# First transposes in halves, fillers of zeros moved, and two heads in 32 rows from batch 4 on, in a fused attention and feed-forward kernel

## The chip, the cores and the metric

The kernel runs on one core of a Trainium2 chip. The metric is device microseconds of one execution of the program. Engines: PE is TensorE, DVE is VectorE, ACT is ScalarE, POOL is GpSimd, SP is SyncE, which here only issues DMAs. "SPq" and "ACTq" are DMAs issued by SyncE and ScalarE.

## The reference

Inputs are `x` (16 batches x 128 rows x 256) and a context (16 x 128 x 64). 16 query heads of width 16 share 4 groups of keys and values, which are the context itself. Then comes a feed-forward layer with 4-bit fake quantisation.

```
q = layernorm(x) -> (b, g, h, s, d)      4 groups g, 4 heads h per group, d = 16
k = v = context  -> (b, g, t, d)
scores = einsum('bghsd,bgtd->bghst', q, k) / sqrt(16)
out = einsum('bghst,bgtd->bghsd', softmax(scores), v)
x = x + out @ Wc.T + bc
y = fake_quant(layernorm(x), s1, -8, 7)
h = fake_quant(relu(y @ W1q.T + b1q), s2, 0, 15)
x = x + h @ W2q.T + b2q
```

## The kernel before

The work goes batch by batch, in periods p = 0 to 15 written out by hand for every engine; semaphores are waited for by hand as well. In period p the kernel computes the maxima of the scores of batch p, the exponents of batch p - 2, and attention (`attend`) and projection (`project`) of batch p - 3. From period 8 on the feed-forward layer runs between them.

*A batch's way.* Statistics of X (`stats1` on VectorE for batches 0 to 3, sums on ScalarE later), the root on GpSimd (`rstd1`, `root1`), and the normalised queries Q (`norm1`: VectorE for batches 0 and 1, GpSimd later). TensorE transposes Q into the bank P_QT (`q_turn`), ScalarE copies that to QT (`q_out`), and TensorE computes scores of two key groups at a time into P_S (`maxima(p, j)`, j = 0, 1). VectorE reduces those to the negated row maxima NMAX (`row_max`), transposes them (`turn_max`), and SyncE's `maxima` writes them by four small DMAs (NMT to QT) into row 16 of each block of 32 rows of QT. The keys have a row of ones there, so the scores of the second pass (`exponents`) come out with the maximum subtracted. ScalarE takes the exponential (`exps`) into PR. `attend` multiplies by V; VectorE's `divide` (four instructions AS, RSUM, ON, ONT) divides by the sums; `project` multiplies by Wc.

*Two layouts of the heads.* The array has four blocks of 32 rows, one for each key group; a head takes 16 of its 32. In the plain layout each of the 4 heads of a group is a 128x128 transpose of its own and a multiplication of 128 columns. In the paired layout (`PAIRED`, line 23: from batch 8 on) two heads share 32 rows: two transposes, one copy of 256 columns, and multiplications `s_max_pair` by keys KP laid twice, block diagonally, over 256 columns. For the exponents the second head of each pair has to stand in rows 0 to 15, so SyncE's `shift(b)` copies it there by four DMAs of 16 KB (QT to QT). The queue of SyncE holds, in period p, `shift(p + 1)`, `maxima(p)`, and then loads (`loads(p)`). `maxima(b)` first waits until the shift of the same batch has landed. KP comes in chunks, by `load_pairs`.

*Order around the change.* In periods 2 to 5 the maxima of half j = 0 stand ahead of the exponents, elsewhere behind them (`scores`). The two use different blocks of rows. `zeros` (`IDLES`, line 185) are multiplications of zeros, 512 columns each, into a bank that nobody reads then. Ten of them stand ahead of the first transposes.

## Time and profile before

| | |
|---|---|
| median of 3 runs | 132.05 us (131.98 to 132.24) |
| the profiled execution | 132.95 us |
| its span, first to last instruction | 131.1 us |
| PE busy | 121.9 us, 93% of the span |
| DVE busy | 108.1 us, 82% |
| POOL, ACT busy | 91.7 and 89.3 us |
| granted TensorE clock | full in all 40 slices |
| DMA | 10.82 MB, busy share 0.74 up to 17.7 us and 0.06 between 50.5 and 76 us |

A busy share is an average over stretches that have different limits. The chain of work that ended last is followed back from the last instruction, at each step to what released it. A timeline gives each row as start, duration, engine, line, operation, written tile <- read tiles, shapes and count; in brackets stands how long the engine had been idle before it and what ended that. An fp32 multiplication has two records (so 8 calls are 16 records), a transpose one.

### The profile page before, as it was taken

Reading aid. Unit: us, or ns where it says so; the run is one execution under the profiler, and the core shown is the slowest. Engines: PE = TensorE matmul, PEld = TensorE weight load, DVE = VectorE, ACT = ScalarE, POOL = GpSimd, SP = SyncE. Lnnn points to the kernel's source line nnn. Section 1 sums busy time; section 2 is a strip of 40 time slices with the busy share of each in tenths; the row PEclk is TensorE's granted clock in tenths of the full one; section 3 lists DMA queues with packets and bytes.
Section 4 is the critical chain, followed back from the end, with each engine's and each line's share of the span. In section 5 each row is a group of like instructions: output and inputs, shape, how many; then the busy total and the mean of one; then the engine's idle time right before and its main releaser. Section 6 shows DMA issues by size and latency. Waiting matters only on the chain.

```text
span 131.1 us, 3224 instructions
## 1 busy us (share of the span) xinstructions
PE 121.9 (93%) x1020; PEld 71.0 (54%) x1020; DVE 108.1 (82%) x227; ACT 89.3 (68%) x162; POOL 91.7 (70%) x203
## 2 busy tenths in 40 slices
PE   7999799999978989998999899999999999999990
PEld 2377363647555845543554647374645334788670
DVE  4388897999797998969999999899999769868342
ACT  4142469586989969877789337566579977557960
POOL 3559595998576889898888898987464703889200
PEclk9999999999999999999999999999999999999999
DMA  3887868235040432000000011010111010022213
GB/s 95 239 311 276 253 193 282 78 49 172 5 157 13 155 81 91 13 15 12 16 8 19 10 23 43 23 48 20 43 23 42 3 45 0 0 86 79 98 64 120
DMA packets 9888, 10.82 MB, mean 83 GB/s; under 512 B 3728, under 2 KB 7568, under 8 KB 9872
## 3 DMA queue, kind: packets, MB, share of 16 engines
q1 hardware_dynamic: 7692, 8.13, 20.6%
q10 hardware_dynamic: 2180, 2.50, 6.5%
q8 instruction: 8, 0.13, 0.4%
q14 instruction: 8, 0.07, 0.2%
HBM read 7.87 MB, written 2.10 MB: 76 GB/s over the span
## 4 chain that ended last, share of the span: by engine, by line
PE 72%; DVE 11%; SPq 4%; issue 4%; DMA 3%; ACT 2%; DVEq 0%; ACTq 0%
PE P_S L836 13%; PE P_PJ L912 9%; PE P_AT L902 9%; PE P_S L824 7%; PE P_H L949 7%; PE P_S L959 5%; PE P_AT L959 4%; PE P_S L830 4%; DVE NMAX L528 4%; PE P_QT L949 4%; PE P_PJ L996 3%; DMA QT<-NMT 3%; PE P_QT L819 3%; SPq L320 2%; SPq L280 2%
## 5 line engine op out<-in xcount | busy, mean ns | idle before, releaser
L528 DVE TENSOR_REDUCE NMAX<-P_S 128x8 f32<-128x1024 f32 x32 | 38.7, 1210 | 5.0 <-PE P_S L824 2.9
L670 ACT ACTIVATE PR<-P_S 128x1024 f32<-128x1024 f32 x32 | 32.5, 1021 | 14.9 <-PE P_S L836 14.7
L836 PE MATMUL P_S<-QT,KT 32*128 32x512 f32 x128 | 33.8, 638 | 2.8 <-DVE NMAX L528 1.8
L714 ACT ACTIVATE HF<-P_H,B,SC 128x512 uint16<-128x512 f32 (+1 forms) x24 | 16.9, 706 | 9.0 <-PE P_H L949 8.5
L824 PE MATMUL P_S<-KT,QT 32*128 32x128 f32 x256 | 18.6, 282 | 0.5 <-ACT QT L676 0.5
L912 PE MATMUL P_PJ<-WCT,ONT 128*128 128x256 f32 x64 | 17.2, 391 | 1.0 <-DVE ONT L569 0.9
L830 PE MATMUL P_S<-KP,QT 32*128 32x256 f32 x128 | 18.1, 400 | 0.0
L824 PEld LDWEIGHTS P_S<-KT,QT 32*128 32x128 f32 x256 | 15.6, 186 | 4.0 <-issue 2.0
L902 PE MATMUL P_AT<-PR,V 128*32 128x512 f32 x128 | 17.0, 604 | 0.1
L836 PEld LDWEIGHTS P_S<-QT,KT 32*128 32x128 f32 x128 | 9.2, 183 | 13.2 <-issue 11.4
L418 POOL TENSOR_SCALAR VE<-MV,SC 128x1 f32<-128x1 f32 x16 | 5.1, 322 | 12.3 <-DVE MV L554 11.1
L559 DVE STREAM_TRANSPOSE AS<-P_AT 128x512 f32<-128x512 f32 x16 | 11.3, 709 | 2.7 <-PE P_AT L902 2.6
L912 PEld LDWEIGHTS P_PJ<-WCT,ONT 128*128 128x128 f32 x64 | 11.0, 190 | 3.6 <-DVE ONT L569 2.0
L949 PE MATMUL P_H<-YT,W1T 128*128 128x512 bf16 (+1 forms) x48 | 12.6, 345 | 0.1
L578 DVE TENSOR_SCALAR HM<-HF 128x1024 bf16<-128x1024 uint16 (+2 forms) x21 | 9.4, 454 | 4.0 <-issue 2.0
L408 POOL TENSOR_TENSOR X<-X,COR 128x256 f32<-128x256 f32 x16 | 11.8, 758 | 0.1
L830 PEld LDWEIGHTS P_S<-KP,QT 32*128 32x128 f32 x128 | 11.1, 184 | 0.7
L468 POOL TENSOR_TENSOR X<-X,BC 128x256 f32<-128x256 f32 x16 | 11.3, 735 | 0.0
L714 ACT ACTIVATE HF<-P_QT,B,SC 128x256 uint16<-128x256 f32 (+1 forms) x15 | 9.9, 659 | 0.8 <-PE P_QT L949 0.8
L676 ACT COPY QT<-P_QT 128x512 f32<-128x512 f32 x8 | 4.7, 584 | 8.4 <-PE P_QT L819 8.4
L435 POOL TENSOR_SCALAR YA<-X,NM,RQ 128x256 f32<-128x256 f32 x16 | 9.1, 570 | 1.7
L424 POOL TENSOR_TENSOR RQ<-VE,HALF 128x1 f32<-128x1 f32 x16 | 9.7, 605 | 0.2
(106 smaller groups left out, 214.6 us busy)
## 6 DMA issues: line engine op xcount, KB each, us to landing
out_x<-X SPq DMA_DIRECT2D x16, 128.0 KB, 1.9
X<-in_x SPq DMA_DIRECT2D x3, 512.0 KB, 5.6
W1R<-in_w1t ACTq DMA_DIRECT2D x2, 512.0 KB, 6.3
W2R<-in_w2t ACTq DMA_DIRECT2D x2, 512.0 KB, 4.7
KP<-in_kp SPq DMA_DIRECT2D x2, 512.0 KB, 3.9
QT<-NMT SPq DMA_DIRECT2D x63, 2.0 KB
V<-in_v SPq DMA_DIRECT2D x2, 256.0 KB, 4.5
KT<-in_kt SPq DMA_DIRECT2D x1, 512.0 KB, 4.2
```

The costliest lines, as they stand in the source:

```text
L408: pool.tensor_tensor(X1[:, b, :], X1[:, b, :], COR[:, :], ALU.add).then_inc(xc_done, 1)
L468: pool.tensor_tensor(X1[:, b, :], X[:, b, :], BC[:, :], ALU.add).then_inc(xb_done, 1)
L528: vec.tensor_reduce(NMAX[:, b % 2, 2 * HG * j:2 * HG * (j + 1)].rearrange("p (g h) -> p g h", h=HG), P_S[:, 2 * j:2 * j + 2, :].rearrange( ...
L670: sc.activation(PR[:, b % 2, 2 * j:2 * j + 2, :], P_S[:, 2 * j:2 * j + 2, :], ACT.Exp).then_inc(pr_done, 1)
L714: sc.activation(HF[:, i % 4, 0:size(i // NF) * S], h_bank(i), ACT.Relu, bias=B12[:, f:f + 1], scale=SC[:, CH:CH + 1]).then_inc(relu_done, 1)
L824: return mm(P_S[:, g, hh * S:(hh + 1) * S], QT[rows, b % RING, hh, :], KT[rows, b, :], start=True, stop=True, tile_position=(32 * g, 0))
L830: return mm(P_S[:, g, 2 * j * S:2 * (j + 1) * S], QT[rows, b % RING, 2 * j, :], KP[rows, b - PAIRED, :, :].rearrange("p h t -> p (h t)"), ...
L836: return mm(P_S[:, g, :], KT[rows, b, :], QT[rows, b % RING, :, :].rearrange("p h s -> p (h s)"), start=True, stop=True, tile_position=(32 ...
L902: last = mm(P_AT[32 * g:32 * (g + 1), :], V1[:, b, g, :], PR[:, b % 2, g, :], start=True, stop=True, tile_position=(0, 32 * g))
L912: last = mm(P_PJ[:, D:2 * D], ONT[:, b % 2, j, :], WCT[:, j, :], start=(j == 0), stop=(j == DH - 1))
L949: last = mm(h_bank(i), W1T[:, j, f * 128:(f + 1) * 128], YT[:, place, j, at], start=(j == 0), stop=(j == DH - 1))
L959: last = mm(o_bank(k), HM[:, place, f, a:a + S], W2T[:, f, :], start=(f == 0), stop=(f == NF - 1))
```

## The change

- `PAIRED` is 4 in place of 8: batches 4 to 7 have the paired layout. KP has 12 batches in place of 8, and comes in three chunks: (4, 8) in period 1, (8, 12) in period 4, (12, 16) in period 6.
- The transposes of batch 0 (`first_q_turn`) go half into P_QT, half into P_AT, each half with its semaphore, and ScalarE copies the halves one after the other (`first_q_out`). TensorE's first scores wait for the first copy, and the third head's for the second.
- `first_variance`: VectorE, not GpSimd, adds epsilon and multiplies for batch 0.
- VectorE computes the statistics of batches 2 and 3 ahead of `norm1(1)`, and sets NMAX to zero ahead of all statistics.
- Zeros: nine for ten at the start, none after the first transposes, none at the end of period 0, and five new ones in period 2, between the maxima and the exponents.

```diff
-    PAIRED = 8
+    PAIRED = 4
...
-        IDLES = {0: (0, 2), 1: (0, 3), 2: (2, 2), 3: (2, 1), 4: (2, 0)}
+        IDLES = {1: (0, 3), 2: (2, 2), 3: (2, 1), 4: (2, 0)}
...
                 if p == 1:
                     load_k(2)
                     load_x(5)
+                    load_pairs(0, PAIRED, 8)
...
                 if p == 4:
-                    load_pairs(0, PAIRED, 12)
+                    load_pairs(1, 8, 12)
...
                 if p == 6:
-                    load_pairs(1, 12, NB)
+                    load_pairs(2, 12, NB)
...
+            def first_variance():
+                dve.wait_ge(mv1_done, 1)
+                vec.tensor_scalar(VE1[:, 0:1], MV1[:, 0:1, 1], EPS, float(HD), ALU.add, ALU.mult).then_inc(ve0_done, 1)
...
+            vec.memset(NMAX[:, :, :], 0.0).then_inc(pads_ready, 1)
             stats1(0, 1)
+            first_variance()
             norm1(0)
             stats1(1, 2)
+            stats1(2, 4)
             norm1(1)
-            vec.memset(NMAX[:, :, :], 0.0).then_inc(pads_ready, 1)
-            stats1(2, 4)
...
+            def first_q_out():
+
+                act.wait_ge(qt0_done, 1)
+                sc.copy(QT[:, 0, 0:2, :], P_QT[:, 0:2 * S].rearrange("p (h s) -> p h s", h=2)).then_inc(qts0_done, 1)
+                act.wait_ge(qt_done, 1)
+                sc.copy(QT[:, 0, 2:4, :], P_AT[:, 0:2 * S].rearrange("p (h s) -> p h s", h=2)).then_inc(qts_done, 1)
...
+            def first_q_turn():
+
+                pe.wait_ge(q_done, 1)
+                for hh in (0, 1):
+                    last = tr(P_QT[:, hh * S:(hh + 1) * S], Q[:, 0, hh, :, :].rearrange("p g d -> p (g d)"), IDF[:, :])
+                last.then_inc(qt0_done, 1)
+                for hh in (2, 3):
+                    last = tr(P_AT[:, (hh - 2) * S:(hh - 1) * S], Q[:, 0, hh, :, :].rearrange("p g d -> p (g d)"), IDF[:, :])
+                last.then_inc(qt_done, 1)
...
                 if j == 0 and 2 <= p < 6:
                     maxima(p, j)
+                    if p == 2:
+
+                        for _ in range(5):
+                            zeros(P_H)
                     exponents(p, j)
...
                         for hh in range(HG):
+                            if p == 0 and j == 0 and hh == 2:
+                                pe.wait_ge(qts_done, 1)
...
-            for _ in range(10):
+            for _ in range(9):
                 zeros(P_PJ)
             pe.wait_ge(idents_ready, 2)
             pe.wait_ge(pads_ready, 1)
-            q_turn(0)
-            for _ in range(2):
-                zeros(P_PJ)
+            first_q_turn()
```

TensorE up to period 2, before. IDLE marks the zeros, `P_QT<-IDF,Q` transposes, `P_S<-KT,QT` maxima, `P_S<-QT,KT` exponents:

```order
L996 MATMUL P_PJ<-IDLE 128x512 x10
L819 MATMUL P_QT<-IDF,Q 128x128 x4
L996 MATMUL P_PJ<-IDLE 128x512 x2
L824 MATMUL P_S<-KT,QT 128x128 x8
L819 MATMUL P_QT<-IDF,Q 128x128 x4
L824 MATMUL P_S<-KT,QT 128x128 x8
L996 MATMUL P_H<-IDLE 128x512 x2
L824 MATMUL P_S<-KT,QT 128x128 x8
L819 MATMUL P_QT<-IDF,Q 128x128 x4
L824 MATMUL P_S<-KT,QT 128x128 x8
L996 MATMUL P_H<-IDLE 128x512 x3
L824 MATMUL P_S<-KT,QT 128x128 x8
```

The same place in the changed kernel:

```order
L1036 MATMUL P_PJ<-IDLE 128x512 x9
L847 MATMUL P_QT<-IDF,Q 128x128 x2
L850 MATMUL P_AT<-IDF,Q 128x128 x2
L855 MATMUL P_S<-KT,QT 128x128 x8
L840 MATMUL P_QT<-IDF,Q 128x128 x4
L855 MATMUL P_S<-KT,QT 128x128 x16
L840 MATMUL P_QT<-IDF,Q 128x128 x4
L855 MATMUL P_S<-KT,QT 128x128 x8
L1036 MATMUL P_H<-IDLE 128x512 x3
L855 MATMUL P_S<-KT,QT 128x128 x8
L1036 MATMUL P_H<-IDLE 128x512 x5
L867 MATMUL P_S<-QT,KT 128x512 x2
```

The first transposes are in two pieces, five zeros are gone ahead of batch 1's scores, and five stand ahead of the first exponents.

TensorE in periods 4 and 5, before (`P_AT<-PR,V` is `attend`, `P_PJ<-WCT,ONT` is `project`):

```order
L824 MATMUL P_S<-KT,QT 128x128 x8
L836 MATMUL P_S<-QT,KT 128x512 x2
L902 MATMUL P_AT<-PR,V 32x512 x4
L996 MATMUL P_H<-IDLE 128x512 x2
L1022 MATMUL P_H<-IDF,AMX 128x128
L836 MATMUL P_S<-QT,KT 128x512 x2
L824 MATMUL P_S<-KT,QT 128x128 x8
L819 MATMUL P_QT<-IDF,Q 128x128 x4
L912 MATMUL P_PJ<-WCT,ONT 128x256 x2
L824 MATMUL P_S<-KT,QT 128x128 x8
L836 MATMUL P_S<-QT,KT 128x512 x2
```

The same place in the changed kernel:

```order
L861 MATMUL P_S<-KP,QT 128x256 x4
L867 MATMUL P_S<-QT,KT 128x512 x2
L942 MATMUL P_AT<-PR,V 32x512 x4
L1036 MATMUL P_H<-IDLE 128x512 x2
L1060 MATMUL P_H<-IDF,AMX 128x128
L867 MATMUL P_S<-QT,KT 128x512 x2
L861 MATMUL P_S<-KP,QT 128x256 x4
L840 MATMUL P_QT<-IDF,Q 128x128 x2
L952 MATMUL P_PJ<-WCT,ONT 128x256 x2
L861 MATMUL P_S<-KP,QT 128x256 x4
L867 MATMUL P_S<-QT,KT 128x512 x2
```

Eight multiplications of 128 columns have become four of 256, and four transposes two; the order is the same.

SyncE's queue from period 3 to 5, before:

```order
L270 DMA V<-in_v 128x512
L320 DMA QT<-NMT 4x4x32 x4
L266 DMA KT<-in_kt 128x1024
L320 DMA QT<-NMT 4x4x32 x4
L273 DMA KP<-in_kp 128x1024
L320 DMA QT<-NMT 4x4x32 x4
L270 DMA V<-in_v 128x1024
```

The same place in the changed kernel:

```order
L272 DMA V<-in_v 128x512
L282 DMA QT<-QT 16x2x128 x4
L323 DMA QT<-NMT 4x4x32 x4
L268 DMA KT<-in_kt 128x1024
L282 DMA QT<-QT 16x2x128 x4
L323 DMA QT<-NMT 4x4x32 x4
L275 DMA KP<-in_kp 128x1024
L282 DMA QT<-QT 16x2x128 x4
L323 DMA QT<-NMT 4x4x32 x4
L272 DMA V<-in_v 128x1024
```

Four shift DMAs now stand ahead of the maxima's four in periods 3, 4 and 5 too, and in 6 likewise.

## Rows read from the trace of the kernel before

**Rows 1.** The page: busy time and share of TensorE; issues and landing of KP.

```profile
PE 121.9 (93%) x1020; PEld 71.0 (54%) x1020; DVE 108.1 (82%) x227; ACT 89.3 (68%) x162; POOL 91.7 (70%) x203
...
KP<-in_kp SPq DMA_DIRECT2D x2, 512.0 KB, 3.9
```

**Rows 2.** The chain that ended last, first 15 us: start, duration, what.

```profile
0.97 4.45 PE P_PJ L996 x10
5.42 0.63 PE P_QT L819 x4
6.07 0.59 ACT QT L676
6.71 1.16 PE P_S L824 x16
...
12.57 2.78 DMA QT<-NMT
```

**Rows 3.** Timeline of all engines, 3 to 14 us.

```profile
3.71 0.19 POOL L353 TENSOR_SCALAR VE<-MV 128x1 f32<-128x1 f32 x1 [1.81 <-DVE MV L490]
...
6.48 0.41 DVE L494 TENSOR_SCALAR Q<-X,MV,RS 128x256 f32<-128x256 f32 x1 [0.95 <-POOL RS L355]
...
6.88 0.69 DVE L487 BATCH_NORM_STATS2 ST<-X 128x6 f32<-128x256 f32 x2
...
7.80 0.66 PE L819 MATMUL P_QT<-IDF,Q 128*128 128x128 f32 x4
...
9.48 0.60 PE L996 MATMUL P_H<-IDLE 128*128 128x512 bf16 x2
...
13.53 1.16 PE L824 MATMUL P_S<-KT,QT 32*128 32x128 f32 x16
```

**Rows 4.** Timeline of TensorE, periods 4 to 10.

```profile
26.49 0.82 PE L824 MATMUL P_S<-KT,QT 32*128 32x128 f32 x10
27.05 0.70 PE L836 MATMUL P_S<-QT,KT 32*128 32x512 f32 x2
27.15 0.50 PE L824 MATMUL P_S<-KT,QT 32*128 32x128 f32 x6
...
28.11 1.07 PE L902 MATMUL P_AT<-PR,V 128*32 128x512 f32 x8
...
32.48 0.82 PE L824 MATMUL P_S<-KT,QT 32*128 32x128 f32 x10
...
44.64 0.70 PE L836 MATMUL P_S<-QT,KT 32*128 32x512 f32 x2
...
50.55 0.70 PE L836 MATMUL P_S<-QT,KT 32*128 32x512 f32 x2
...
63.80 0.70 PE L836 MATMUL P_S<-QT,KT 32*128 32x512 f32 x2
...
64.88 1.07 PE L902 MATMUL P_AT<-PR,V 128*32 128x512 f32 x8
```

**Rows 5.** Timeline of VectorE, 22.9 to 50.4 us: its waits for TensorE.

```profile
33.69 1.22 DVE L528 TENSOR_REDUCE NMAX<-P_S 128x8 f32<-128x1024 f32 x1 [0.33 <-PE P_S L824]
35.23 0.72 DVE L559 STREAM_TRANSPOSE AS<-P_AT 128x512 f32<-128x512 f32 x1 [0.32 <-PE P_AT L902]
...
40.26 1.22 DVE L528 TENSOR_REDUCE NMAX<-P_S 128x8 f32<-128x1024 f32 x1 [0.68 <-PE P_S L824]
...
45.96 1.23 DVE L528 TENSOR_REDUCE NMAX<-P_S 128x8 f32<-128x1024 f32 x1 [0.17 <-PE P_S L824]
```

**Rows 6.** Timeline of SyncE: shift of batch 8, then maxima of batch 7.

```profile
49.81 2.63 SPq L280 DMA_DIRECT2D QT<-QT x4
52.49 2.33 SPq L320 DMA_DIRECT2D QT<-NMT x4
```

**Rows 7.** The chain that ended last, periods 10 to 12, as rows 2.

```profile
68.94 0.38 ACT QT L678
...
74.53 1.60 DMA QT<-NMT
```

More of the change, by code:

```diff
@@ L135, in xattn_ffn @@
         shifted = [sem(f"shifted{i}") for i in range(RING)]
-        kp_in = [sem("kp_in0"), sem("kp_in1")]
+        kp_in = [sem(f"kp_in{c}") for c in range(3)]
         x_in = [sem(f"x_in{c}") for c in range(len(CX))]
@@ L144, in xattn_ffn @@
         st1_done, mv1_done, ve1_done, rs1_done, nm1_done, q_done = (sem(n) for n in ("st1_done", "mv1_done", "ve1_done", "rs1_done", "nm1_done", "q_done"))
+        ve0_done = sem("ve0_done")
         sum1_done, ssq1_done = sem("sum1_done"), sem("ssq1_done")
+        qt0_done, qts0_done = sem("qt0_done"), sem("qts0_done")
         qt_done, qts_done, xb_done = sem("qt_done"), sem("qts_done"), sem("xb_done")
@@ L350, in rstd1 @@
             def rstd1(a, b, c):
-                pool.wait_ge(mv1_done, b)
-                pool.tensor_scalar(VE1[:, a:b], MV1[:, a:b, 1], EPS, float(HD), ALU.add, ALU.mult).then_inc(ve1_done, 1)
-                pool.wait_ge(ve1_done, c + 1)
+                if a == 0:
+                    pool.wait_ge(ve0_done, 1)
+                else:
+                    pool.wait_ge(mv1_done, b)
+                    pool.tensor_scalar(VE1[:, a:b], MV1[:, a:b, 1], EPS, float(HD), ALU.add, ALU.mult).then_inc(ve1_done, 1)
+                    pool.wait_ge(ve1_done, c)
                 pool.tensor_tensor(RS1[:, a:b], VE1[:, a:b], HALF[:, a:b], ALU.pow).then_inc(rs1_done, 1)
@@ L364, in root1 @@
                 pool.tensor_scalar(VE1[:, a:b], SSQ1[:, a:b], float(HD) / D, EPS * HD, ALU.mult, ALU.add).then_inc(ve1_done, 1)
-                pool.wait_ge(ve1_done, c + 1)
+                pool.wait_ge(ve1_done, c)
                 pool.tensor_tensor(RS1[:, a:b], VE1[:, a:b], HALF[:, a:b], ALU.pow).then_inc(rs1_done, 1)
@@ L372, in norm1 @@
                 wait(pool, qt_done, b - RING + 1)
+                if b == 2:
+                    pool.wait_ge(q_done, 2)
                 pool.tensor_scalar(heads(Q, b), heads(X, b), NM1[:, b:b + 1], RS1[:, b:b + 1],
@@ L750, in _ @@
             sc.activation(WARM[:, :], MAG[:, :], ACT.Exp, scale=0.0).then_inc(warm_done, 1)
-            q_out(0)
+            first_q_out()
             load_w1(0)
@@ L871, in maxima @@
                     if j == 0:
-                        pe.wait_ge(qts_done, p + 1)
+                        if p == 0:
+                            pe.wait_ge(qts0_done, 1)
+                        else:
+                            pe.wait_ge(qts_done, p + 1)
                         if p == CK[chunk(CK, p)][0]:
                             pe.wait_ge(kt_in[chunk(CK, p)], 16)
-                        if p in (PAIRED, 12):
+                        if p in (PAIRED, 8, 12):
                             pe.wait_ge(kp_in[(p - PAIRED) // 4], 16)
@@ L1115 @@
     kt[:, 16] = 1.0
-    kp = _np.zeros((4, 32, 8, 2, T), ctx.dtype)
-    kp[:, 0:16, :, 0] = kp[:, 16:32, :, 1] = kt[:, 0:16, 8:]
+    kp = _np.zeros((4, 32, 12, 2, T), ctx.dtype)
+    kp[:, 0:16, :, 0] = kp[:, 16:32, :, 1] = kt[:, 0:16, 4:]
     v1 = _np.zeros((T, B, 4, 32), ctx.dtype)
@@ L1124 @@
         'kt': kt.reshape(128, B, T),
-        'kp': kp.reshape(128, 8, 2, T),
+        'kp': kp.reshape(128, 12, 2, T),
         'v1': v1,
```

## The prediction

> **What bounds the kernel now.** I read the busy shares first, then the chain of work that ended last, then the timelines of the two stretches that the change touches, and last SyncE's queue. TensorE is busy 93% of the span [rows 1], but the reader must ask in each stretch which wait ends last. In the first 15.4 us the chain is: ten multiplications by zeros, the four transposes of batch 0, ScalarE's copy, the first scores, and then the small DMAs that carry the negated maxima, whose last one takes 2.78 us to land at 15.35 [rows 2]. After that TensorE and VectorE take turns. From 22.9 to 50.4 us VectorE is nearly full: TensorE makes it wait only 0.33, 0.32, 0.68 and 0.17 us, 1.5 us in all [rows 5]. So in batches 4 to 7 a faster TensorE can win at most that, however much of its own work disappears. After about 63 us TensorE is bound mostly by its own order, which the change leaves alone, so what is won before should arrive at the end.
>
> **The start, step by step.** (1) The variance step moves from GpSimd to VectorE. GpSimd starts it 0.09 us after the statistics and needs 0.19 us [rows 3]; on VectorE, which has just made its input, I take 0.15 us off. The normalised batch 0 is then ready at about 4.85. (2) That would be worth nothing while the zeros run: ten take 4.45 us [rows 2], so one takes 0.43. With nine, the transposes begin near 5.0 instead of 5.42. 0.43 us for 512 columns is the 1.2 GHz pace. The five zeros after them in the new place should take 0.22 each, as the pairs of zeros at 9.48 show (0.60 for two, overlapping) [rows 3].
> (3) Half the transposes: 0.63 us for four, so 0.32 for two. ScalarE's copy of four heads takes 0.59 [rows 2], of two heads 0.38 [rows 7]. The first scores then start about 0.8 us after the transposes instead of 1.29: at 5.8, not 6.71, a gain of 0.9. The second copy ends at about 6.2, before the first half of the scores (1.16/2 = 0.58 us) is through. Scores of the first two groups end near 6.95. (4) VectorE now does both remaining statistics before it normalises batch 1. Those are 0.69 us from 6.88 on, and about 0.3 more, until now behind that step (at 6.48) [rows 3]. If the X chunk is there at 5.6, batch 1 is normalised from 6.6 to 7.0. So its transposes, 7.80 before [rows 3], start at 7.15: the gain shrinks to 0.65 at the second half of batch 0's scores and at the issue of its maxima's DMAs (the last at 12.57 before [rows 2], 11.9 now). (5) Two zeros at 9.48 go, and TensorE reaches batch 2's maxima at about 12.3 instead of 13.53 [rows 3]. That by itself wins nothing, since the exponents behind them wait for the DMA. Into that wait go the five zeros: 12.3 + 1.1 for the maxima + 5 x 0.22 = 14.5. The DMA should land at 15.35 - 0.65 = 14.7. So the zeros cost nothing as long as they end first; without that cover they would cost 1.1. **Term: -0.65.** Its bounds: 0 (the DMA lands when the bulk loads let it, whatever its issue) and -0.9 (it lands before the zeros end at 14.5). I take the one between, because issue and bulk loads of ScalarE's queue move together.
>
> **Batches 4 to 7 in pairs.** The multiplications stream the same columns, 4 of 256 for 8 of 128 per half. (6) Two transposes fewer per batch (about 0.3 us of TensorE), and a copy 0.2 us shorter for ScalarE. For batches 4 to 7 the transposes stand ahead of the projection, which waits for VectorE there, or ahead of scores that wait for a reduction. Value 0 each; if VectorE were not the cover, -0.2 each. (7) Periods 4 and 5 put the maxima ahead of the exponents. The block takes 28.11 - 26.49 = 1.62 us there, against 64.88 - 63.80 = 1.08 where exponents go first and the maxima are pairs [rows 4]. The exponents start at 27.05, when 10 of the 16 records of the maxima have started and 6 come later [rows 4]. With pairs there are 8 records in place of 16. If still 6 may be outstanding, the exponents start almost at once. Bounds for the new block: 1.08 and 1.62. I take 1.2, nearer to the paired row. The Trainium skill, "TensorE: Matmul & The Clock Gate", in "Step-by-step: what each phase is for", says that only weight loads are pulled ahead and that "The MATMULs themselves stay in program order". By that rule the exponents would wait for the last pair and the block would stay near 1.6, so that this term would be about -0.1 and the time 131.3; the row, with exponents starting before six earlier records, speaks against it. (8) In period 4 the shorter block is hidden: VectorE has no wait until 33.36 [rows 5]. In period 5, scores start at 32.48 [rows 4], set by a reduction of VectorE, so at most 0.1 earlier. VectorE's reduction then begins at 33.5 instead of 33.69, ends at 34.75, and attention is ready at about the same time. VectorE's next chain, 35.23 before [rows 5], starts at 34.8. That is 0.4. (9) With exponents first, maxima by pairs are ready about 0.07 sooner; VectorE waits for them in periods 6 and 7: 0.1 together. **Term: -0.5**, with bounds 0 (the block stays 1.62) and -1.5 (all of VectorE's waits go).
>
> (10) Keys for batches 4 to 7 are loaded in period 1, 512 KB, behind 512 KB of X. The earlier pair loads took 3.9 us [rows 1]. Issued near 16.6 and behind X, they land by about 24.5; the maxima want them at 25.8. Value 0; if not covered, the delay is what they are late, up to 1. (11) SyncE now issues four shift DMAs for each of batches 4 to 7, ahead of the four for the maxima of the batch before. They take 2.63 and 2.33 us [rows 6]. So from the copy's end to landing: 2.63 + 0.05 + 1.75 (three of four issues) + 1.60 for the last [rows 7] = 6.05 us. Exponents two periods later need them. The copy of batch 8 ends as its shifts start, 49.81 [rows 6], 5.2 us after period 7 starts at 44.64 [rows 4], so two periods must last 5.2 + 6.05 = 11.25. They last (50.55 - 26.49)/2 = 12.03 [rows 4], less the gain. Cover of about 0.5 us remains: value 0, bounds 0 and +2.3 (worked out below).
>
> Sum: -0.65 - 0.5 = -1.15 on a span of 131.1 in a profiled execution of 132.95 us. The median of the runs is 132.05, 0.9 below that execution; taken off there, it gives 130.9.
>
> **Rivals.** A: *the pairs are hidden.* The maxima-first block stays at 1.62 us, or VectorE's own work covers it. For: VectorE idles only 1.5 us there. Against: 0.65 of that sits right where the block ends. Time 132.05 - 0.65 = 131.4. B: *the DMA does not come earlier.* The last maxima of batch 0 are delayed by bulk loads: 2.78 us against 1.60 when the queues are quiet [rows 2, 7]. If W1, W2 and X set the time, the start gives nothing: 132.05 - 0.5 = 131.55. The Trainium skill, "DMA: Bandwidth & Descriptors", in "Queues, rings and completion order", says each DMA engine takes a ring's descriptors in order. By it small DMAs stand behind bulk loads issued before them, the time would be B's, and both rows fit it.
> C, *slower: the maxima come late in every period.* SyncE's queue has gained 16 DMAs, and 512 KB loads stand ahead of the shifts. For batch 10 the copy's end (68.94 + 0.38) to landing (74.53 + 1.60) took 6.8 us [rows 7], not 6.05. With 1.18 more for bulk traffic (2.78 - 1.60) it is 8.0, two periods last 13.2, and the four from 4 to 8 take 26.4 instead of 24.06: +2.3, less 0.65, so 133.7. It decides from 6.8 us on (the pairs lose their gain) and from 7.1 on (slower overall). Against it: at batch 7 the issues keep to 2.63 and 2.33 [rows 6].
> D, *slower: the clock.* The granted clock is at full in every slice, yet the first zeros run at the 1.2 GHz pace and those at 9.48 at 2.4 [rows 2, 3]. Removed zeros leave gaps up to about 0.3 us between 5.7 and 10 us, in which it was busy with zeros. If TensorE went back to 1.2 GHz there, its four score blocks of 1.16 would double, about +3 after cover: 135.
> E: nothing arrives, A and B together: 132.05.
>
> **How the numbers follow.** Forecast 0.50, A 0.17, B 0.13, C 0.13, D 0.03, E 0.04. Of C about half I count as fully slower (0.07); the other half only eats gain, 0.06, no change. Faster 0.50 + 0.17 + 0.13 = 0.80; same 0.06 + 0.04 = 0.10; slower 0.07 + 0.03 = 0.10. About 0.2% (0.26 us) is what a measurement of this kernel can tell from none. The time is the forecast's, 130.9. The range takes in A, B and E and the better bounds (-0.9 and -1.0 of the possible -1.5: 130.1), and leaves out C and D: 130.1 to 132.2.
>
> **What would show it.** Steps 1 to 3: the first scores near 5.8. Step 4: transposes of batch 1 near 7.15. Step 5: exponents of batch 0 start near 14.7 with the five zeros just done; if they start at the zeros' end, the filler costs. Step 7: a block under 1.3 us in period 5. Step 8: attention's VectorE chain of batch 2 near 34.15 (35.23 - 1.1). Step 11: no wait for the maxima's DMA at periods 6 to 9; such waits of over 0.3 us make C. The prediction is wrong if the exponents of batch 0 still start after 15.2, or if scores of batch 8 start later than 49.8 instead of about 49.4.

## The result and the profile after

| | before | changed |
|---|---|---|
| median of 7 runs each, side by side | 132.37 us (131.98 to 132.63) | 131.50 us (131.25 to 135.96) |
| ratio, 95% interval | | 0.9952 [0.9929, 0.9976] |
| the profiled execution, its span | 132.95, 131.1 | 132.22, 130.4 |
| PE, DVE busy | 121.9, 108.1 us | 121.0, 107.9 us |

The ratios leave out slow runs (over 1.5% above the kernel's fastest, often with a fallen granted clock), which medians and spreads include. The ratio is worth -0.64 us (0.0048 x 132.4), where -1.15 was forecast: right in sign, about half in size. Two later comparisons of the same two kernels gave 0.9924 [0.9892, 0.9955] and 0.9904 [0.9866, 0.9941]. The forecast, 130.9 on 132.05, is a ratio of 0.991: outside the first interval and inside both later ones. So how much of the total is missing is less certain than which step missed, which all three profiles of the changed kernel show alike.

**The start.** The chain that ended last, changed kernel (start, duration, what; compare [rows 2]):

```profile
0.97 4.02 PE P_PJ L1036 x9
4.99 0.62 PE P_QT L847 x2
5.61 0.43 PE P_AT L850 x2
...
6.07 1.39 PE P_S L855 x16
...
12.18 2.91 DMA QT<-NMT
```

The transposes start at 4.99, as forecast. But two of them take 0.62, which is the 1.2 GHz pace that the zeros run at (the granted clock reads 1.00 from 0 to 5 us all the same, so the pace is told from the durations), and the scores 1.39 where 1.16 is usual, so they begin at 6.07 (5.8 forecast). The last of the first maxima's DMAs is issued at 12.18, not 11.9, and lands 2.91 us later. The timeline of TensorE shows what follows (in brackets: idle time before, and what ended it):

```profile
12.50 1.16 PE L855 MATMUL P_S<-KT,QT 32*128 32x128 f32 x16
13.60 1.25 PE L1036 MATMUL P_H<-IDLE 128*128 128x512 bf16 x5
15.12 1.13 PE L867 MATMUL P_S<-QT,KT 32*128 32x512 f32 x4 [0.28 <-DMA QT<-NMT]
```

The same exponents in the kernel before:

```profile
15.40 1.13 PE L836 MATMUL P_S<-QT,KT 32*128 32x512 f32 x4 [0.70 <-DMA QT<-NMT]
```

The zeros are done and TensorE still waits 0.28 us for the DMA: the filler costs nothing. The exponents start at 15.12, against 15.40 before: -0.28 in place of -0.65.

**Pairs.** TensorE in periods 4 and 5 (compare [rows 4]):

```profile
26.24 0.48 PE L861 MATMUL P_S<-KP,QT 32*128 32x256 f32 x2
26.26 0.70 PE L867 MATMUL P_S<-QT,KT 32*128 32x512 f32 x2
...
27.32 1.06 PE L942 MATMUL P_AT<-PR,V 128*32 128x512 f32 x8
...
32.17 0.70 PE L861 MATMUL P_S<-KP,QT 32*128 32x256 f32 x4
32.62 0.70 PE L867 MATMUL P_S<-QT,KT 32*128 32x512 f32 x2
...
33.67 1.06 PE L942 MATMUL P_AT<-PR,V 128*32 128x512 f32 x8
```

In period 4 the exponents start 0.02 us after the maxima, and the block takes 27.32 - 26.24 = 1.08 (1.62 before, 1.2 forecast). In period 5 they start 0.45 after, and the block takes 1.50. What keeps them is in SyncE's queue:

```profile
25.53 2.64 SPq L282 DMA_DIRECT2D QT<-QT  x4
28.22 2.32 SPq L323 DMA_DIRECT2D QT<-NMT  x4
30.58 0.44 SPq L268 DMA_DIRECT2D KT<-in_kt  x1
```

The maxima of batch 3 in the kernel before:

```profile
26.48 2.22 SPq L320 DMA_DIRECT2D QT<-NMT  x4
```

The maxima of batch 3 now stand behind the shift of batch 4: their issues run from 28.22, 26.48 before, and the last one starts near 29.97. The exponents at 32.62 need it. VectorE in period 5 (compare [rows 5]):

```profile
34.81 0.72 DVE L572 STREAM_TRANSPOSE AS<-P_AT 128x512 f32<-128x512 f32 x1 [0.24 <-PE P_AT L942]
...
37.04 0.33 DVE L532 TENSOR_SCALAR SC<-SC 128x2 f32<-128x2 f32 x1
37.27 1.21 DVE L541 TENSOR_REDUCE NMAX<-P_S 128x8 f32<-128x1024 f32 x1
```

VectorE before, the first reduction of period 4 and the second of period 5:

```profile
28.25 1.20 DVE L528 TENSOR_REDUCE NMAX<-P_S 128x8 f32<-128x1024 f32 x1
...
37.53 1.23 DVE L528 TENSOR_REDUCE NMAX<-P_S 128x8 f32<-128x1024 f32 x1
```

The reduction at 37.27 is 0.26 ahead of before (37.53), the same as the 0.25 in period 4: step 8 brought nothing. The remaining 0.4 of the 0.67 us by which VectorE's last score reduction is early comes from period 7 on, mostly from steps whose code is unchanged (the experiment on collisions, below). It does not come evenly: by the second reduction of period 7 the lead is 0.53, at both reductions of period 8 0.38 and 0.14, and at the second of period 9 0.56.

The first scores of period 8, for which the prediction had named 49.8 us as the sign of being wrong and 49.4 as its own value, start at

```profile
50.01 0.70 PE L867 MATMUL P_S<-QT,KT 32*128 32x512 f32 x2
```

(50.55 before; 49.80 and 49.66 in the two later profiles).

### The profile page after: what moved, and what is told of

It reads as the page before. It is cut to its first block, busy times and chain, and to the rows that moved or that the text cites. A ratio compares the mean times of both kernels' runs of the same rounds, so it can differ in the third digit from the quotient of the medians.

```text
span 130.4 us, 3103 instructions
## 1 busy us (share of the span) xinstructions
PE 121.0 (93%) x948; PEld 68.2 (52%) x948; DVE 107.9 (83%) x228; ACT 88.9 (68%) x163; POOL 91.6 (70%) x202
## 4 chain that ended last, share of the span: by engine, by line
PE 69%; DVE 20%; issue 4%; DMA 2%; SPq 1%; DVEq 1%; ACT 0%
PE P_S L867 12%; PE P_PJ L952 11%; PE P_AT L942 8%; PE P_H L989 8%; DVE NMAX L541 7%; PE P_S L861 6%; PE P_S L999 5%; PE P_AT L999 4%; PE P_QT L989 4%; DVE AS L572 4%; PE P_S L855 3%; PE P_PJ L1036 3%; DVE ON L576 3%; DMA QT<-NMT 2%; PE P_QT L840 2%
## 5 line engine op out<-in xcount | busy, mean ns | idle before, releaser
L861 PE MATMUL P_S<-KP,QT 32*128 32x256 f32 x192 | 27.2, 399 | 0.0
L861 PEld LDWEIGHTS P_S<-KP,QT 32*128 32x128 f32 x192 | 16.7, 184 | 1.7 <-issue 0.4
L591 DVE TENSOR_SCALAR HM<-HF 128x1024 bf16<-128x1024 uint16 (+2 forms) x21 | 8.5, 411 | 3.9 <-ACT HF L735 3.0
L855 PE MATMUL P_S<-KT,QT 32*128 32x128 f32 x128 | 9.3, 287 | 0.3 <-ACT QT L690 0.2
L433 POOL TENSOR_TENSOR RQ<-VE,HALF 128x1 f32<-128x1 f32 x16 | 9.1, 569 | 0.2
L855 PEld LDWEIGHTS P_S<-KT,QT 32*128 32x128 f32 x128 | 7.9, 191 | 2.5 <-ACT QT L690 1.3
L999 PE MATMUL P_S<-W2T,HM 128*128 128x256 bf16 x64 | 9.1, 272 | 0.0
```

The source lines that it names most:

```text
L855: return mm(P_S[:, g, hh * S:(hh + 1) * S], QT[rows, b % RING, hh, :], KT[rows, b, :], start=True, stop=True, tile_position=(32 * g, 0))
L861: return mm(P_S[:, g, 2 * j * S:2 * (j + 1) * S], QT[rows, b % RING, 2 * j, :], KP[rows, b - PAIRED, :, :].rearrange("p h t -> p (h t)"), ...
L999: last = mm(o_bank(k), HM[:, place, f, a:a + S], W2T[:, f, :], start=(f == 0), stop=(f == NF - 1))
```

## The experiments

Several kernels ran side by side on one chip, with the kernel before among them. "Lead in period 4" and "in period 5" are by how much VectorE's first reduction of period 4 and its second of period 5 start earlier than before's (28.25 and 37.53), in each kernel's profile.

| kernel | median us | ratio to before | leads in periods 4, 5 |
|---|---|---|---|
| the start alone | 132.15 | 0.9893 [0.985, 0.9936] | 0.16, 0.15 |
| pairs alone | 131.27 | 0.9832 [0.9796, 0.9869] | 0.39, 0.85 |
| no five zeros | 134.56 | 0.9897 [0.9838, 0.9957] | -4.63, -4.61 |
| bulk loads behind the first maxima | 132.66 | 0.993 [0.9892, 0.9967] | -1.70, -1.75 |
| changed, second comparison | 132.04 | 0.9924 [0.9892, 0.9955] | 0.47, 0.45 |
| pairs alone, second | 131.38 | 0.9891 [0.9849, 0.9932] | 0.32, -0.45 |
| bulk loads later | 135.78 | 1.0008 [0.9964, 1.0052] | -0.27, -0.35 |
| maxima ahead of shifts, everywhere | 138.48 | 1.0386 [1.0329, 1.0442] | 0.64, 1.09 |
| maxima ahead of the shift, period 3 | 132.3 | 0.9932 [0.9909, 0.9954] | 0.91, 1.38 |
| keys of batch 3's load later | 132.16 | 0.9914 [0.9883, 0.9944] | 0.89, 0.45 |
| before, bias steps later | 132.58 | 0.9951 [0.9924, 0.9977] | -0.16, -0.17 |
| changed, four zeros back | 133.13 | 0.9969 [0.9934, 1.0004] | 0.30, -0.60 |
| changed, fourth DMA by ScalarE | 131.04 | 0.9831 [0.9789, 0.9872] | 0.61, 1.08 |
| pairs alone, fourth DMA by ScalarE | 131.55 | 0.9866 [0.9828, 0.9904] | 0.19, -0.68 |
| changed, third comparison | 132.01 | 0.9904 [0.9866, 0.9941] | 0.60, 0.59 |
| pairs alone, third | 132.74 | 0.9902 [0.986, 0.9944] | 0.26, -0.73 |

The table has to be read with care. A lead in period 4 differs from one execution to the next: the kernel before with later bias steps is the same program up to period 8, and its profile lags by 0.16. The growth from period 4 to period 5 is what repeats. The ratios don't add up from the leads either: the start alone has a ratio worth 1.4 us and leads by 0.15, and pairs alone, at 0.9832 in one comparison, is at 0.9891 and 0.9902 in two others. So the leads tell what a step is worth, and the ratios only which whole kernel is faster beside another in one comparison.

**The start alone** (the changed kernel with `PAIRED` back).

```diff
-    PAIRED = 4
+    PAIRED = 8
```

> The changed kernel with the paired layout from batch 8 on, as before; the start is the changed one. My theory after the result: the start is worth 0.3 us (15.12 against 15.40 at the first exponents) and the pairs about 0.4, so this kernel is 0.3 faster than before, 0.4 slower than the changed one. Rival (the start gives all, the pairs are hidden by VectorE): 0.8 faster than before. Rival (the start gives nothing, its clock rises late): no change against before.

The chain of this kernel:

```profile
5.02 0.50 PE P_QT L846 x2
...
5.97 1.16 PE P_S L854 x16
...
11.84 3.35 DMA QT<-NMT
```

Issued 0.73 earlier than before, the last DMA lands 0.16 earlier (15.19, before 15.35): 3.35 us in place of 2.78. In this profile rival B holds almost fully. It is an execution of 133.45 us, where the median is 132.15.

**Pairs alone** (the kernel before with `PAIRED = 4`, its keys and their loads).

> The kernel before with the paired layout from batch 4 on and nothing else. My theory: 0.4 us faster than before, with the block of maxima and exponents in period 4 at 1.08 us in place of 1.62 and VectorE's chain of batch 2 some 0.15 to 0.4 earlier. Rival (hidden by VectorE): within 0.1 of before.

TensorE in period 5, then VectorE:

```profile
32.03 0.48 PE L831 MATMUL P_S<-KP,QT 32*128 32x256 f32 x2
32.17 0.70 PE L837 MATMUL P_S<-QT,KT 32*128 32x512 f32 x2
...
33.23 1.06 PE L903 MATMUL P_AT<-PR,V 128*32 128x512 f32 x8
```

```profile
34.36 0.72 DVE L560 STREAM_TRANSPOSE AS<-P_AT 128x512 f32<-128x512 f32 x1
...
36.60 0.17 DVE L520 TENSOR_SCALAR SC<-SC 128x2 f32<-128x2 f32 x1
36.68 1.22 DVE L529 TENSOR_REDUCE NMAX<-P_S 128x8 f32<-128x1024 f32 x1
```

The block is 1.20 and VectorE does not wait before these steps. The lead grows from 0.39 to 0.85: step 8's price is 0.46 us, as forecast (0.4), when the maxima are there in time.

**No five zeros** (the loop of five `zeros(P_H)` taken out of period 2).

> The changed kernel without the five zeros of period 2. If they lie inside the wait for the DMA (they end at about 14.85, the DMA lands at 15.09), this changes nothing in time. If they cost, it is up to 0.3 us faster. If TensorE's idle 1.4 us there brings the clock down to 1.2 GHz, it is slower by 1 us or more, with multiplications of zeros or transposes near 16 to 20 us at twice the duration.

TensorE of its profile:

```profile
6.14 2.08 PE L855 MATMUL P_S<-KT,QT 32*128 32x128 f32 x16
8.15 1.11 PE L840 MATMUL P_QT<-IDF,Q 128*128 128x128 f32 x4
...
23.00 1.11 PE L840 MATMUL P_QT<-IDF,Q 128*128 128x128 f32 x4
...
25.35 0.70 PE L867 MATMUL P_S<-QT,KT 32*128 32x512 f32 x2
```

The transposes take 1.11 us for four, not 0.66: the 1.2 GHz pace by their duration, up to about 24 us, though the granted clock reads 1.00 in every stretch of 5 us up to there. Runs went from 131.71 to 137.02. The pace was low at 8.15 already, ahead of where the zeros were taken out, so this profile does not show that they hold the clock up. But four of the six runs have a mean granted clock of 0.962 to 0.987, and of 25 runs of the changed kernel only one is under 0.99 (0.975). That speaks for the five zeros, by one comparison. What they are worth stays open; the ratio is within the changed kernel's.

**Bulk loads behind the first maxima**: does other traffic hold up the small DMAs?

```diff
                 if p == 1:
-                    act.dma_start(WCT[:, :, :], wct).then_inc(wct_in, 16)
-                    load_w2(0)
...
+                    act.wait_ge(nm_row[0], 64)
+                    act.dma_start(WCT[:, :, :], wct).then_inc(wct_in, 16)
+                    load_w2(0)
```

> The changed kernel, with the loads of WCT and of the first half of W2 issued only when the maxima of batch 0 have landed. If the 2.91 us of the last small DMA are those bulk loads (and the tail of W1), it lands in about 1.6 to 2.0 us and the first exponents start at 14.85, where the five zeros end, 0.25 us earlier. Rival (the latency has nothing to do with them): 2.9 us again and exponents at 15.1. The end may be later, since W2 comes later and VectorE's search over it waits.

```profile
11.87 2.43 DMA QT<-NMT
...
14.32 0.37 ACTq L802
...
14.73 4.51 DMA W2R<-in_w2t
```

This chain shows the last small DMA landing in 2.43 us in place of 2.91, at 14.30, and the first exponents start at 14.47, when the zeros end. In the profiles with the new start and these loads in place it takes 2.67 to 3.35. So loads of ScalarE's queue are likely a part of what delays the maxima; it is one profile. But W2 comes later, VectorE waits for it, and the granted clock falls in the wait, which the busy times by stretch show (column PEclk, here 0.73; before had 1.00 in the same stretch):

```profile
20.00:25.00 5.00, 4.17 (x22) 0.86 (x18) 3.70 (x5) 1.99 (x5) 3.86 (x8) 0.73 0.84 306
```

**Bulk loads later** (WCT in period 2, W2's first half behind one sum of squares).

> The changed kernel with the load of WCT moved to period 2 and that of the first half of W2 0.8 us later, behind one sum of squares. By the bulk-load theory the last small DMA of batch 0 lands near 14.2 and the first exponents start where the five zeros end, 0.3 to 0.6 us earlier than in the changed kernel, and as W2 is there by about 18 most of it stays at period 4. By the rival (latency without them) nothing moves.

Its last maxima DMA took longer still (11.92 to 15.62), and the exponents began at 15.67. The median rose to 135.78, and in six of its twelve runs the mean granted clock was 0.962 to 0.975. Moving those loads by a little is no cure, and this profile does not bear out that they are what delays the DMA: with WCT out of the way it took 3.70.

**Changed and pairs alone again.**

> The changed kernel again, beside the next three on one chip. Theory (start 0.1 to 0.3 us because bulk loads hold the first maxima, pairs about 0.5 to 1): 0.6 to 1.3 us faster than before. If runs at a late clock rise (first transposes at the 1.2 GHz pace) make up the spread, this profile has a rise between 4 and 7 us, and the first exponents still near 15.1.

> The pairs alone again. If the start is worth nothing, this kernel and the changed one are within 0.3 us. If the start gives 0.65 as predicted, this one is 0.65 slower than the changed one. If the start's missing zeros cost, it is faster than the changed one.

The changed kernel repeats: the block of period 5 is long (1.54, and 1.53 in the third profile), no gain there. Pairs alone is another story than in its first profile: the exponents start only at 33.33, 1.23 after the maxima at 32.10, and a lead of 0.32 becomes a loss of 0.45. The shift of batch 4 had taken 3.44 us to issue, not 2.65.

**Maxima ahead of the shifts, everywhere**: is it the queue?

```diff
             for p in range(NB):
+                maxima(p)
                 if PAIRED <= p + 1 < NB:
                     shift(p + 1)
-                maxima(p)
```

> The changed kernel with SyncE's maxima(p) ahead of shift(p + 1) in every period. In the changed kernel the last small DMA of batch 3, pushed behind the shift of batch 4, has its packets at 31.91 us, beside a 512 KB load, and the exponents of period 5 start 0.45 us behind the maxima, against 0.02 in period 4. If that is the queue's doing, they start within 0.15 us here, the block is 1.1 to 1.2 us in place of 1.50, and the time falls by 0.2 to 0.3 us. If VectorE's reduction holds them (it ends at 32.17), nothing changes.

The lead grows by 0.45 from period 4 to 5. Later the maxima of paired batches come too late, since each has to wait until its own shift has landed. TensorE at period 8:

```profile
50.71 1.22 PE L867 MATMUL P_S<-QT,KT 32*128 32x512 f32 x2 [1.61 <-DMA QT<-NMT]
```

1.61 us of waiting, then half pace (two records in 1.22, not 0.70). Such waits come twice more, 0.87 at 103.20 and 2.23 at 109.45, 4.7 us in all, and the kernel is 5 us slower. The mechanism is rival C's, maxima late behind shifts, though it takes another order of the queue and three places, not every period.

**The same in period 3 only, and the load of keys out of the way.**

```diff
-                if PAIRED <= p + 1 < NB:
+                if PAIRED < p + 1 < NB:
                     shift(p + 1)
                 maxima(p)
+                if p + 1 == PAIRED:
+                    shift(p + 1)
```

> The changed kernel, with SyncE's maxima(3) ahead of shift(4) in period 3 alone. Swapping everywhere was slower (later shifts held the maxima from batch 6 on), but up to period 7 it was ahead. By the theory that the shift of batch 4 pushes the maxima of batch 3 into the exponents of period 5, these start within 0.15 us of the block's start, VectorE's second reduction of period 5 comes 0.4 to 0.5 us earlier against period 4 than in the changed kernel, and the time is 0.3 to 0.6 us lower. Rival (the gain is lost again before period 8, in collisions or later waits): the block shortens, the time does not.

```diff
                 if p == 3:
-                    load_k(3)
...
                     load_pairs(1, 8, 12)
+                    load_k(3)
```

> The changed kernel with the 512 KB load of the keys for batches 8 to 15 one period later, behind the pair load. If what delays the last small DMA of batch 3 (its packets half a microsecond behind the even spacing of 0.56) is that load right behind it, the spacing is even here, it lands 0.5 us earlier and the block of period 5 is about 1.2 us, in place of 1.50. If the shift ahead of it alone is the cause, packets and block stay.

The swap gains 0.47 in period 5 (lead 0.91 to 1.38), and pays in period 6, as TensorE's row there shows:

```profile
38.28 1.20 PE L869 MATMUL P_S<-QT,KT 32*128 32x512 f32 x2 [1.31 <-DMA QT<-NMT]
```

SyncE's queue shows why:

```profile
27.83 3.62 SPq L282 DMA_DIRECT2D QT<-QT  x4
```

The shift of batch 4 is later (27.83 to 31.45), so are the maxima of batch 4 behind it, and TensorE waits 1.31 us and falls to the lower pace. But 3.62 us is itself 0.98 more than the 2.64 of the changed kernel. The last of these DMAs lands at 38.24 (36.67 + 1.57); without the 0.98 it would be some 37.3 by this estimate, ahead of the end of VectorE's reduction at 37.4, for which the exponents wait as well. So this profile does not show that the swap by itself makes batch 4 late. Moving the keys' load does nothing: the exponents of period 5 start 0.91 after the maxima (32.43, 31.52), though the maxima's DMAs were issued from 27.60 on, 0.43 us sooner than in the changed kernel's second profile, where the exponents start at 32.43 too. So the load of keys is not what holds the last DMA, which took about 3.1 us here (from 29.34). Putting the maxima first wins in period 5; that the whole gains by it is not shown (0.9932, and 0.9914 for the kernel with the keys moved).

**Collisions of VectorE and GpSimd**: the kernel before with its seven bias steps in period 9.

```diff
-        BIAS2 = {8: range(0, 3), 9: range(3, 7)}
+        BIAS2 = {9: range(0, 7)}
```

> The kernel before, with GpSimd's three steps for the second bias moved from period 8 to period 9; nothing else. In the profile of before VectorE's HM takes 0.99 us at 59.42, when GpSimd's B <- B,TB had begun at 59.40; in the changed kernel it begins at 59.27, GpSimd's at 59.28, and takes 0.42. By the theory that whichever of the two begins first holds the other up, HM takes about 0.45 us here and the second reduction of period 9 comes some 0.5 us earlier than before, so part of what the changed kernel's profile gained from period 9 on is no work of the pairs. Rival (HM waits for something else): it still takes 0.9 or more.

The timelines of VectorE and GpSimd at period 9, in the kernel before, in the changed one, and VectorE's in this experiment:

```profile
59.42 0.99 DVE L578 TENSOR_SCALAR HM<-HF 128x1024 bf16<-128x1024 uint16 x1
...
59.40 0.73 POOL L386 TENSOR_TENSOR B<-B,TB 128x256 f32<-128x256 f32 x1
```

```profile
59.27 0.42 DVE L591 TENSOR_SCALAR HM<-HF 128x1024 bf16<-128x1024 uint16 x1
...
59.28 1.00 POOL L395 TENSOR_TENSOR B<-B,TB 128x256 f32<-128x256 f32 x1
```

```profile
59.58 0.44 DVE L578 TENSOR_SCALAR HM<-HF 128x1024 bf16<-128x1024 uint16 x1
```

Before, GpSimd starts 0.02 us first, and VectorE's step takes 0.99. In the changed kernel VectorE starts 0.01 us first, takes 0.42, and GpSimd's takes 1.00. With GpSimd's step out of the way it takes 0.44. The reduction at the end of period 9 moved by 0.42 in the changed kernel (lead 0.14 to 0.56) and by 0.43 in this one (-0.17 to 0.26). So 0.42 us of the 0.67 in the first profile goes with a difference of some 0.03 us in the two starts, not with work saved. The swings before it are partly of unchanged steps too: VectorE's product ON takes 0.43 in period 7 of the changed kernel against 0.68 before, and 0.67 in period 8 against 0.42. The moved bias steps gave a ratio of 0.9951, as much as the change did in its first comparison, though its own profile loses that lead again by period 12.

**Four zeros back**: two after the first transposes, two at the end of period 0, as before.

> The changed kernel with the two zeros after the first transposes and the two at the end of period 0 put back, the five of period 2 kept. If the start gains nothing because the small DMAs of batch 0 land when the bulk loads let them, this costs 0 to 0.2 us. If the removed zeros make the clock rise late or fall, this is faster, and fewer of its runs have a mean granted clock under 0.99. If TensorE's order sets the start, it is 0.9 us slower.

The first exponents start at 15.17, straight behind the zeros, and the chain that ended last runs through these and not through the DMA: with four zeros more ahead of it the filler has no cover left. In this execution the shift of batch 4 took 3.46 us and TensorE waited for the maxima in period 5, which costs 0.90 of lead. So its median says little about zeros.

**The fourth DMA of batch 3's maxima by ScalarE**, in the 1.5 us in which it idles in period 4, on the changed kernel and on pairs alone. Nothing else in SyncE's queue changes its place.

```diff
-                for q in range(3 if b == 0 else 4):
+                for q in range(3 if b in (0, 3) else 4):
...
+            def fourth_of_3():
+                act.wait_ge(nmt_done, 4)
+                act.dma_start(QT[HD::32, 3 % RING, :, 96:128], NMT[96:96 + G * HG, 1, :]).then_inc(nm_row[3 % RING], 16)
...
+                if p == 4:
+                    fourth_of_3()
```

> The changed kernel, with the fourth DMA of the maxima of batch 3 issued by ScalarE in period 4, in its idle 1.5 us, in place of SyncE. SyncE's last one then starts near 29.2 and ScalarE's near 28.8, instead of 29.8. Theory (the shift of batch 4 in SyncE's queue holds the maxima of batch 3 and eats what the shorter block gives): the exponents of batch 3 start about 0.5 us sooner against the maxima of period 5, the block is 1.1 to 1.25 us as in period 4, VectorE's second reduction of period 5 is 0.40 to 0.47 us sooner against the start of period 4 than in the changed kernel; and, since only one DMA is moved and the shift is not, TensorE has no new DMA wait in period 6 (unlike the 1.31 us when the maxima went ahead of the shift). Rival (it is SyncE's latency or the load of keys, not the queue): block stays 1.4 to 1.5. Time 0 to 0.4 us under the changed kernel of this call, ratio 0.987 to 0.993; less may be left since VectorE and GpSimd get in each other's way differently later.

> The kernel before with pairs from batch 4 on alone, and the same fourth DMA by ScalarE. If the start of the change gives 0.3 us as in the profiles, this is 0.3 us slower than the changed kernel with that DMA; if the start gives nothing in the time, as pairs alone against the changed kernel hinted (0.989 against 0.992), the two are the same within 0.2 us. Ratio to before 0.984 to 0.991. Period 5 block 1.1 to 1.25 us.

> The changed kernel once more beside the other three: ratio 0.992 to 0.995 as in the two runs so far; block of period 5 near 1.5 us.

> Pairs from batch 4 alone once more. Theory that start and pairs add up: 0.15 to 0.3 us slower than the changed kernel of this call. Rival that the start's share is lost in the order of the engines later: same or faster than the changed kernel, ratio 0.983 to 0.991.

TensorE in period 5 of the changed kernel with that DMA, and VectorE's second reduction:

```profile
31.80 0.48 PE L867 MATMUL P_S<-KP,QT 32*128 32x256 f32 x2
31.94 0.70 PE L873 MATMUL P_S<-QT,KT 32*128 32x512 f32 x2
...
33.00 1.06 PE L948 MATMUL P_AT<-PR,V 128*32 128x512 f32 x8
```

```profile
36.38 0.17 DVE L532 TENSOR_SCALAR SC<-SC 128x2 f32<-128x2 f32 x1
36.45 1.23 DVE L541 TENSOR_REDUCE NMAX<-P_S 128x8 f32<-128x1024 f32 x1
```

The block is 1.20, the lead goes from 0.61 to 1.08 in period 5, and all of it is kept (1.08 in period 6 too, no DMA wait). The median is 131.04 against 132.01 for the changed kernel beside it, and the ratio to before 0.9831: this version beats both kernels. Leaving out the longest run of each (137.35 and 138.48), all its runs (130.66 to 131.48) lie under all of the changed kernel's (131.54 to 132.44). The medians differ by 0.97, of which period 5 accounts for 0.47; where the rest comes from is not shown. One DMA of 2 KB on another queue is what step 8 lacked.

Pairs alone with the same DMA does not get there, since again the shift itself is late:

```profile
25.61 3.66 SPq L280 DMA_DIRECT2D QT<-QT  x4
29.31 1.98 SPq L321 DMA_DIRECT2D QT<-NMT  x3
```

## Why the prediction came out half

**Steps 1, 2: right.** The normalised batch 0 was ready at 4.80 (4.85 forecast), and the transposes started at 4.99.

**Step 3: off by 0.27.** It took over the durations of the kernel before, and they were longer here, at the slower pace of the zeros. When the pace rises differs from one execution to the next, so the step was right in the third comparison (transposes 0.41, scores at 5.91 with 1.16) and wrong in the first.

**Step 4: mostly right.** Batch 1's transposes started at 7.39 in the first profile, and at 6.94 to 7.50 in the others with the new start (8.15 in the one without the five zeros, at half pace); 7.15 was forecast.

**Step 5: the term was mis-sized.** Over seven profiles with the new start (the changed kernel twice, start alone, ScalarE's fourth DMA, maxima ahead of shifts everywhere and in period 3, keys later) the last DMA was issued at 11.71 to 12.18, 11.90 on average, as forecast (11.9); in six with the old start at 12.24 to 12.81, 12.46 on average. It landed 2.87 us later on average with the new start (2.67 to 3.35) and 2.73 with the old (2.58 to 2.85). So of 0.56 us at the issue about 0.4 arrived; by the start of the first exponents it is 14.83 in eight profiles against 15.23 in six, 0.40. The first profile shows 0.28. So the term was -0.65 and measured -0.28 in the first profile, about -0.4 on average. The reason given for it, "issue and bulk loads of ScalarE's queue move together", did not hold: an earlier small DMA was on its way longer, most of all in the start alone (3.35). That the loads make it longer is argued from two experiments that point different ways (2.43 and 3.70), not shown. The Trainium skill, "DMA: Bandwidth & Descriptors", in "Queues, rings and completion order", says that each DMA engine takes a ring's descriptors in order. Read as rival B read it, with the small DMAs behind the loads, that gives no gain at all; the rows lie between it and the forecast. The five zeros cost nothing, as said, where TensorE waited for the DMA; where it landed at 14.44 (the swap in period 3) they ended at 14.42, just in time.

**Steps 6, 10: right**, nothing appears there.

**Step 7: right in kind, better in size**: 1.08 us in period 4, where 1.2 was forecast. The Trainium skill, "TensorE: Matmul & The Clock Gate", in "Step-by-step: what each phase is for", says that MATMULs stay in program order. By that rule the exponents would start behind the maxima that stand ahead of them; the trace does not agree, since they start 0.02 us after the first of these maxima (26.24, 26.26) and before the later ones.

**Step 8: the size was right and the cover missed.** It is worth 0.45 to 0.47 us (pairs alone, both changes of SyncE's order, ScalarE's fourth DMA), 0.4 forecast, but in all three profiles of the changed kernel it was 0 (the lead changes by +0.01, -0.02 and -0.01 from period 4 to 5). It looked only at VectorE and TensorE in period 5. The exponents there need the maxima of batch 3, and step 11 had put the shift of batch 4 ahead of them.

**Step 11: this is where the reasoning failed.** It put the term at 0 after testing the cover once, at period 8 (two periods must last 11.25 us and last 12.03; its sum of 6.05 is 6.03, which changes nothing), and not at period 5, where the shift is new in the queue. There it took 32.62 - 25.53 = 7.1 us from shift to exponents: 2.64 + 0.05 + 1.75 as forecast, and 2.65 for the last DMA to land where 1.60 had been taken from a quiet stretch [rows 7]. With 1.60 it would have landed at 31.57, before the maxima at 32.17, and without the shift ahead of it the 2.65 would have been covered as well; it took both. A landing time of another stretch had been taken for this one. Why the last DMA takes 2.65 us here is open: the load of keys behind it is ruled out. Rival C had named the mechanism, and even the number from which it decides (6.8), but as something of every period: it happened in one, and cost 0.45 us, not 2.3. At periods 6 to 9 there was no such wait in the first two profiles, as forecast. In the third, the shift of batch 5 took 3.40 us to issue, and the exponents of period 6 waited for the DMA:

```profile
38.42 0.70 PE L867 MATMUL P_S<-QT,KT 32*128 32x512 f32 x2 [0.81 <-DMA QT<-NMT]
```

The first profile has an idle time of 0.69 in this place, ended by VectorE, so the DMA's share is about 0.1 us.

**Step 9: cannot be told** apart from the collisions, which move the same rows by 0.25 to 0.6 us either way; it cites no row for its 0.07 us.

Of the rivals, B is partly true (a quarter of the gain at the issue did not reach the landing), C in one period. A comes nearest to the time of the first comparison (131.4), but with other terms: its pairs gave nothing, as measured, yet because the transfer and not VectorE's work was late, and its start gave 0.65, not 0.28. D did not happen in the changed kernel's profiles; after waits for DMA of 1.3 and 1.6 us TensorE did fall to the lower pace in the experiments. Whether start and pairs add up in the time is not settled. With the fourth DMA on both, the median is 131.04 with the new start and 131.55 without, but the profile without it has the late shift of batch 4, which may be the whole difference; and pairs alone had a ratio of 0.9832 once, as low as any.

**Open:** why the shift of batch 4 takes 3.4 to 3.9 us to issue in five profiles (three of pairs alone's four, counting the one with ScalarE's DMA, four zeros back, and 3.62 in the swap of period 3) and 2.63 to 2.66 in all others with pairs, the changed kernel's three among them. Other shifts have it too: 3.66 for batch 9 in the kernel before, 3.40 for batch 5 in the changed kernel's third profile. In the four profiles where the maxima of batch 3 stand behind the late shift, 0.8 to 1.0 us of lead is lost in period 5. It may be what makes the runs of pairs alone spread (130.8 to 134.9), which is not shown. It came in three of four profiles with the old start and in two of eleven with the new one, too few to say that the new start protects from it.

## What to carry to other kernels

When a change puts new DMAs into a queue, check the latency of what stands behind them in the first period in which they are new, against its own reader, and not only where the queue is in its steady state. When moving a step in such a queue wins in one period and loses in later ones, try moving a single small DMA to an engine that idles there. Of a small gain seen after the changed stretch, ask first whether two engines merely changed the order in which they start.

## What was not expected of the hardware

A VectorE step and a GpSimd step that start within 0.02 us of each other: one takes its usual time and the other is stretched, 0.99 with 0.73 before, 0.42 with 1.00 in the changed kernel. The Trainium skill, "SBUF — State Buffer", in "SBUF: two separate sides", says that the port pair shared by the two is held for the whole instruction by whichever starts first, where VectorE's is in a two-port mode or has two inputs in SBUF. Which mode this step was in no trace shows; the first two traces agree with the rule in which step is stretched. The changed kernel's second profile does not: GpSimd's is recorded at 59.03 and VectorE's at 59.04, and it is GpSimd's that takes 1.01 (VectorE's 0.42). Whether the rule or the order of records 0.01 us apart fails there is open. The pace of TensorE's first work varies between executions of the same kernel: the first two transposes took 0.62 in one profile of the changed kernel and 0.41 in another, and the granted clock reads 1.00 from 0 to 5 us in both. A small DMA of 2 KB that is issued 0.7 us earlier into the same loads can land only 0.16 us earlier.
